# All 64 projections placed in the neighbour search of an adaptive graph convolution, kept as f32 until the mixing

### What does this kernel compute?

```python
def _ada_gcn(xn, weight, bias):                    # xn: N, B, L
    x_norm = xn / jnp.maximum(jnp.linalg.norm(xn, axis=-1, keepdims=True), 1e-12)
    mean_sim = jnp.einsum('nbl,mbl->nm', x_norm, x_norm) / B
    k = max(int(N * 0.3), 1)
    _, idx = jax.lax.top_k(mean_sim, k + 1)
    ...
    A = jnp.where(mask, mean_sim, jnp.zeros((), mean_sim.dtype))   # k neighbours of each node, not itself
    deg = A.sum(axis=0)
    dinv = jnp.where(deg > 0, jax.lax.rsqrt(deg), jnp.zeros((), deg.dtype))
    An = dinv[:, None] * A * dinv[None, :]
    xw = jnp.einsum('nbl,lo->nbo', xn, weight)     # weight: the input adj, 128 x 128
    out = jnp.einsum('sd,sbl->dbl', An, xw) + bias
    return out

h = jnp.maximum(_layernorm(x, axis=-1), 0.0)
x = x + _L0_gnn_ref(h, adj, L0_gnn_bias)
```

### What does the change do?

All 64 projections are made before the mixing. ScalarE copies each from PSUM, unscaled, as plain f32 over the two f16 halves of its own batch, whose bytes it fills exactly. In the mixing VectorE scales it by the node norms (now held in PSUM) into a ring of four, ScalarE rounds the high half into place, and GpSimd subtracts the low half, four batches ahead of the mixing. Only the first four high and low halves come before mixing, and mixing starts once all projections are copied and the whole adjacency is split. The scaling and splitting of the weight is placed ahead of the last group's unit vectors, and two projections ahead of the last group of the Gram. A small copy on VectorE in the last three rounds of the first phase is dropped.

```diff
+        norm_scale = cross[:, 2 * P:4 * P].rearrange("p (b c) -> p b c", c=NC)
+        def project_bank(b):
+            return bank[b % 2] if b < 4 else (bank[0], bank[1], gram[0], gram[2])[b % 4]
+        def xw_whole(b):
+            return parts[:, b].rearrange("p h n -> p (h n)").bitcast(f32)
...
-            for b in range(EARLY):
...
+            for b in range(AHEAD):
                 xw_lo_part(b, b % 4)
-            with pool.Fori(0, 5) as p:
+            with pool.Fori(0, 7) as p:
                 for i in range(8):
-                    xw_lo_part(p * 8 + i + EARLY, (i + EARLY) % 4)
+                    xw_lo_part(p * 8 + i + AHEAD, (i + AHEAD) % 4)
                     add_x(p * 8 + i, i)
...
+            def keep_xw(b):
+                act.wait_ge(xw_ready, b + 1)
+                nc.scalar.activation(xw_whole(b), project_bank(b)[:], ACT.Copy).then_inc(xw_kept, 1)
...
-            def early_scale(b):
-                act.wait_ge(xw_ready, b + 1)
-                if b >= 4:
-                    act.wait_ge(xw_lo, b - 3)
-                for c in range(NC):
-                    last = nc.scalar.activation(wide[:, b % 4, c * P:(c + 1) * P], bank[b % 2][:, c * P:(c + 1) * P],
-                                                ACT.Copy, scale=node_norm[:, b, c:c + 1])
-                last.then_inc(early_wide, 1)
...
+            nc.scalar.activation(norm_scale, node_norm[:], ACT.Copy, scale=NORM_SCALE).then_inc(norm_scaled, 1)
+            for b in range(4, B):
...
+                if COPIED_AN <= b < COPIED_AN + NC:
+                    act.wait_ge(an_wide, b - COPIED_AN + 1)
+                    nc.scalar.activation(an_hi[:, b - COPIED_AN], sim[:, b - COPIED_AN],
+                                         ACT.Copy).then_inc(an_hi_ready, 1)
+                if b >= COPIED_HI:
+                    xw_hi_part(b - COPIED_HI, (b - COPIED_HI) % 4)
+                keep_xw(b)
+            for b in range(B - COPIED_HI, AHEAD):
+                xw_hi_part(b, b % 4)
...
-                elif live:
-                    add_eps = nc.vector.tensor_copy(power[:, i % 4, var_cols], power[:, (i - 1) % 4, var_cols])
...
+            dve.wait_ge(norm_scaled, 1)
             def scale_by_norm(b, i):
-                dve.wait_ge(xw_ready, b + 1)
-                dve.wait_ge(xw_lo, b - 3)
+                dve.wait_ge(xw_kept, b + 1)
+                if i >= 4:
+                    dve.wait_ge(xw_lo, b - 3)
                 nc.vector.tensor_tensor(
-                    wide[:, i % 4].rearrange("p (c l) -> p c l", c=NC), bank[i % 2][:].rearrange("p (c l) -> p c l", c=NC),
-                    node_norm[:, b, :].unsqueeze(2).to_broadcast([P, NC, P]), ALU.mult).then_inc(xw_wide, 1)
+                    wide[:, i % 4].rearrange("p (c l) -> p c l", c=NC), xw_whole(b).rearrange("p (c l) -> p c l", c=NC),
+                    norm_scale[:, b, :].unsqueeze(2).to_broadcast([P, NC, P]), ALU.mult).then_inc(xw_wide, 1)
...
+            def project(b):
+                if b >= 8:
+                    pe.wait_ge(xw_kept, b - 3)
+                elif 2 <= b < 6:
+                    pe.wait_ge(xw_kept, b - 1)
...
             pe.wait_ge(wide_ready, B)
+            pe.wait_ge(w_split_ready, 1)
+            for b in range(FIRST):
+                project(b)
             first_half(NG + 4, NG + 4)
...
+            for b in range(4, PROJECTED_FLAG):
+                project(b)
...
+            pe.wait_ge(xw_kept, B)
+            pe.wait_ge(an_hi_ready, NC)
+            pe.wait_ge(an_ready, NC)
+            for b in range(MIX_BANKS):
+                mix(b, b)
+            with pe.Fori(1, B // 4) as p:
                 for i in range(4, 8):
-                    second_half(p * 4 + (i - 4), i)
-            with pe.Fori((B - EARLY) // 4, B // 4) as p:
-                for i in range(B - EARLY, B - EARLY + 4):
-                    mix(p * 4 + (i - (B - EARLY)), i)
+                    mix(p * 4 + (i - 4), i)
```

More of the change, by code:

```diff
@@ L57, in adaptive_gcn_block @@
     SEGS = 4
[L58 to L62, removed]
+    FIRST = 2
+    PROJECTED_FLAG, PROJECTED_DEG, PROJECTED_ROW = 40, 45, 48
+    COPIED_STD, COPIED_DEG, COPIED_AN, COPIED_HI = 5, 45, 52, 62
+    AHEAD = 4
     MIX_BANKS = 4
@@ L188, in adaptive_gcn_block @@
         w_max_ready = sem("w_max_ready")
+        w_first_max = sem("w_first_max")
         w_row_ready = sem("w_row_ready")
@@ L216, in adaptive_gcn_block @@
         xw_ready = sem("xw_ready")
-        early_wide = sem("early_wide")
+        xw_kept = sem("xw_kept")
         xw_wide = sem("xw_wide")
@@ L318, in _ @@
                 first_half(q, q)
-            pool.wait_ge(norm_kept, NG)
-            nc.gpsimd.tensor_scalar_mul(node_norm[:], node_norm[:], NORM_SCALE).then_inc(norm_scaled, 1)
             pool.wait_ge(diagonal_full, 1)
@@ L343, in add_x @@
                 nc.gpsimd.tensor_tensor(y, y, x_ring[:, u, j, :], ALU.add).then_inc(added, 1)
-            for b in range(EARLY):
[L346 to L350, removed]
+            for i in range(2):
+                pool.wait_ge(kept_first, i + 1)
+                nc.gpsimd.tensor_tensor(adjacency_lo[:, i], adjacency[:, i], upper_half(adjacency, i),
+                                        ALU.subtract).then_inc(kept_split, 1)
+            for b in range(AHEAD):
                 xw_lo_part(b, b % 4)
-            with pool.Fori(0, 5) as p:
+            with pool.Fori(0, 7) as p:
                 for i in range(8):
-                    xw_lo_part(p * 8 + i + EARLY, (i + EARLY) % 4)
+                    xw_lo_part(p * 8 + i + AHEAD, (i + AHEAD) % 4)
                     add_x(p * 8 + i, i)
-            for b in range(40, B - G):
-                if b + EARLY < B:
-                    xw_lo_part(b + EARLY, (b + EARLY) % 4)
+            for b in range(56, B - G):
+                if b + AHEAD < B:
+                    xw_lo_part(b + AHEAD, (b + AHEAD) % 4)
                 add_x(b, b)
@@ L415, in _, with xw_hi_part @@
                 first_half(q, q)
+            def keep_xw(b):
+                act.wait_ge(xw_ready, b + 1)
+                nc.scalar.activation(xw_whole(b), project_bank(b)[:], ACT.Copy).then_inc(xw_kept, 1)
+            def xw_hi_part(b, k):
+                act.wait_ge(xw_wide, b + 1)
+                nc.scalar.activation(parts[:, b, 0, :], wide[:, k], ACT.Copy).then_inc(xw_hi, 1)
+            for b in range(FIRST):
+                keep_xw(b)
             act.wait_ge(gram_done, 1)
@@ L421, in _ @@
             nc.scalar.activation(sim[:, 0, P:N], gram[0][:, P:N], ACT.Copy, scale=SIM_SCALE).then_inc(act_evac, 1)
-            act.wait_ge(norm_scaled, 1)
-            def early_scale(b):
-                act.wait_ge(xw_ready, b + 1)
-                if b >= 4:
-                    act.wait_ge(xw_lo, b - 3)
-                for c in range(NC):
-                    last = nc.scalar.activation(wide[:, b % 4, c * P:(c + 1) * P], bank[b % 2][:, c * P:(c + 1) * P],
-                                                ACT.Copy, scale=node_norm[:, b, c:c + 1])
-                last.then_inc(early_wide, 1)
[L434 to L441, removed]
+            for b in range(FIRST, 4):
+                keep_xw(b)
             act.wait_ge(turned, 2)
@@ L446, in _ @@
             nc.scalar.activation(sim[:, 3, 0:3 * P], cross[:, 0:3 * P], ACT.Copy).then_inc(lower_full, 1)
-            for b in range(1, EARLY):
-                if b == EARLY_STD:
+            act.wait_ge(norm_kept, NG)
+            act.wait_ge(lower_full, 2)
+            nc.scalar.activation(norm_scale, node_norm[:], ACT.Copy, scale=NORM_SCALE).then_inc(norm_scaled, 1)
+            for b in range(4, B):
+                if b == COPIED_STD:
                     act.wait_ge(row_means, 1)
                     nc.scalar.activation(row_std[:], row_mean[:, :, 1], ACT.Sqrt).then_inc(row_std_ready, 1)
-                if b == EARLY_DEG:
+                if b == COPIED_DEG:
                     act.wait_ge(deg_taken, 1)
                     nc.scalar.activation(deg_root[:], deg[:], ACT.Sqrt).then_inc(deg_root_ready, 1)
[L454 to L460, removed]
+                if COPIED_AN <= b < COPIED_AN + NC:
[4 more added lines that the diff above has]
+                    xw_hi_part(b - COPIED_HI, (b - COPIED_HI) % 4)
+                keep_xw(b)
+            for b in range(B - COPIED_HI, AHEAD):
+                xw_hi_part(b, b % 4)
             def scale_and_bias(b, i):
@@ L470, in second_half @@
             def second_half(b, i):
-                if i + EARLY < B:
-                    xw_hi_part(b + EARLY, (i + EARLY) % 4)
+                if i + AHEAD < B:
+                    xw_hi_part(b + AHEAD, (i + AHEAD) % 4)
                 scale_and_bias(b, i)
@@ L477, in _ @@
                 second_half(b, b)
-            with act.Fori(1, 5) as p:
+            with act.Fori(1, 7) as p:
                 for i in range(8, 16):
                     second_half(p * 8 + (i - 8), i)
-            for b in range(40, B - G):
+            for b in range(56, B - G):
```

(109 more changed lines are left out.)

### What does the profiler show before the change?

How to read it: one execution, slowest core, us unless ns; L and a number is a source line. 1 busy time by engine, 2 the same in 40 slices (tenths; PEclk the granted TensorE clock), 3 DMA queues, 4 the chain that set the end, 5 groups by cost and what they waited for, 6 DMA issues and landing times.

```text
span 402.2 us, 11269 instructions
## 1 busy us (share of the span) xinstructions
PE 359.5 (89%) x3254; PEld 239.6 (60%) x3254; DVE 197.8 (49%) x615; ACT 231.4 (58%) x446; POOL 298.8 (74%) x300
## 2 busy tenths in 40 slices
PE   1399999999999989652689999999999999999996
PEld 0378878788787868541545555555555555544442
DVE  5888878887787864899772222222222222100001
ACT  2999889898898742895564434433333334433330
POOL 0799999999999976476637977777777777754442
PEclk9999999999999989998599999999999999999999
DMA  6443342243232050000000746354544546476643
GB/s 215 157 137 128 108 153 104 104 145 116 104 115 93 1 205 7 0 2 2 2 1 33 230 157 208 117 197 134 179 155 157 160 153 178 135 255 200 198 150 137
DMA packets 26449, 50.61 MB, mean 126 GB/s; under 512 B 1728, under 2 KB 1856, under 8 KB 26432
## 3 DMA queue, kind: packets, MB, share of 16 engines
q1 hardware_dynamic: 26432, 50.40, 38.2%
HBM read 33.62 MB, written 16.78 MB: 125 GB/s over the span
## 4 chain that ended last, share of the span: by engine, by line
PE 82%; DVE 11%; ACT 3%; DMA 2%; issue 2%; SPq 0%; DVEq 0%
PE gram L991 10%; PE gram L993 10%; PE gram L992 10%; PE gram L893 9%; PE bank L862 7%; PE gram L898 5%; PE gram L900 5%; PE cross L895 4%; PE own_bank L993 3%; PE own_bank L991 3%; PE own_bank L992 3%; PE bank L931 2%; PE bank L932 2%; PE bank L933 2%; DMA x_ring<-in_x_dram 2%; DVE an_hi L665 2%
## 5 line engine op out<-in xcount | busy, mean ns | idle before, releaser
L333 POOL TENSOR_TENSOR parts<-wide,parts 128x512 f32 (+1 forms) x64 | 75.8, 1186 | 47.1 <-ACT parts L439 47.1
L343 POOL TENSOR_TENSOR h_ring<-h_ring,x_ring 128x512 f32<-128x512 f32 x62 | 78.5, 1267 | 24.5 <-ACT h_ring L467 24.5
L439 ACT ACTIVATE parts<-wide 128x512 f16<-128x512 f32 (+1 forms) x64 | 43.0, 675 | 78.5 <-DVE wide L823 78.5
L823 DVE TENSOR_TENSOR wide<-bank,node_norm 128x512 f32<-128x512 f32 x44 | 30.3, 691 | 109.8 <-PE bank L933 109.8
L893 PE MATMUL gram<-parts 128*128 (+4 forms) x256 | 77.3, 303 | 1.1
L302 POOL TENSOR_TENSOR parts<-wide,parts 128x512 f32 (+1 forms) x64 | 74.1, 1160 | 5.3 <-ACT parts L390 5.3
L297 POOL TENSOR_TENSOR squares_lo<-squares 128x512 f16<-128x512 f32 x64 | 66.6, 1041 | 11.8 <-ACT squares L384 11.8
L991 PE MATMUL gram<-an_hi,parts 128*128 128x512 f16 x180 | 68.2, 379 | 0.0
L992 PE MATMUL gram<-an_hi,parts 128*128 128x512 f16 x180 | 68.2, 379 | 0.0
L993 PE MATMUL gram<-an_lo,parts 128*128 128x512 f16 x180 | 68.2, 379 | 0.0
L895 PE MATMUL cross<-parts 128*128 (+1 forms) x256 | 56.6, 221 | 0.0
(11 more groups left out here) (153 smaller groups left out, 643.6 us busy)
## 6 DMA issues: line engine op xcount, KB each, us to landing
x_ring<-in_x_dram SPq DMA_DIRECT2D x63, 512.0 KB, 4.0
out_dram<-h_ring SPq DMA_DIRECT2D x31, 512.0 KB, 3.0
x_ring<-in_x_dram SPq DMA_DIRECT2D x2, 256.0 KB, 2.8
out_dram<-h_ring SPq DMA_DIRECT2D x2, 256.0 KB, 2.1
w<-in_adj_dram SPq DMA_DIRECT2D x1, 64.0 KB, 6.3
bias_t<-in_L_gnn_bias_dram SPq DMA_DIRECT2D x1, 0.5 KB, 6.4
```

The source lines that it names most:

```text
L333: nc.gpsimd.tensor_tensor(parts[:, b, 1, :], wide[:, k], parts[:, b, 0, :], ALU.subtract).then_inc(xw_lo, 1)
L343: nc.gpsimd.tensor_tensor(y, y, x_ring[:, u, j, :], ALU.add).then_inc(added, 1)
```

### What were the times without the change?

| what | value |
|---|---|
| time, median of 3 runs | 404.56 us |
| profiled execution: its own time, span | 404.17 us, 402.2 us |
| busy in the span: TensorE, VectorE, ScalarE, GpSimd | 359.5, 197.8, 231.4, 298.8 us |
| last matmuls of the Gram; first read of it | 161.75 us; 162.00 us |
| granted TensorE clock, 190 to 200 us; from 210 us on | 0.50; 1.00 |
| ScalarE, one 128x512 copy f32 to f16 (line 390) | 623 ns |
| loads and stores together, 340 to 380 us | 198 to 211 GB/s |

### Faster or slower?

Change in run time: -6.4%.

The changed kernel takes 378.31 us (median of 4 runs, 377.73 to 379.15) beside 404.02 us for the kernel before on the same chip: a ratio of 0.9364, 95% interval 0.934 to 0.9388, so 25.7 us less. The profiled execution took 379.15 us with a span of 377.2 us, where before it was 404.17 and 402.2 us.

What follows compares the result with a forecast made beforehand. TensorE was taken as the limit in the mixing: start near 205 us, 64 batches (163 us) to 368, tail of some 4 and 2.4 us to 375, GpSimd stalls to 377 us; range 369 to 387.

Steps and rivals of the forecast that it cites:

- The mixing without projections: In the mixing, 44 projections of about 0.73 us leave, 32 us less; 64 batches at 2.55 us take 163 us.
- The end of the Gram 3 us sooner: Ahead of the mixing, shorter VectorE operations and the dropped copy, less some 2 us, end the Gram about 3 us sooner.
- The start of the mixing near 205 us, set by the projections: After the Gram, about 60 projections (some 42 us) plus 3 us for first scale, split and subtract; mixing starts near 205 us.
- The quieter search: In the neighbour search GpSimd no longer splits, so four VectorE operations of 5.43 us near the first phase's end shrink.
- Stalls from GpSimd in the mixing: In the mixing, GpSimd's 2.43 us per batch, just under TensorE's 2.55, may add stalls: 377 us in place of 375.
- The rival that would have made the kernel slower: In the mixing, VectorE's scaling stretches GpSimd's operations to 1.55 us: 3.1 us per batch, kernel about 410 us; slower: chance 0.03.
- The total: The whole kernel takes 377 us, from 369 to 387, with a chance of 0.95 of being faster.
- the tail: Behind the last mixing batch, some 4 us more to the end of the span.
- the step from span to timed run: The timed run is longer than the profiled span by the usual 2.4 us.

### Why was the prediction right, and where it was not?

**The main cause.** The kernel got faster because 44 projections left a stretch where TensorE was the limit for one where it stood idle about half of the time. With these 44 put back into the mixing, and all else of the change kept, the kernel took 408.13 us, not 378.31; with 24 put back, 394.50 us. Each projection costs the mixing 0.67 us, and the mixing shrank from 195.4 to 166.0 us, for which it starts 4.4 us later. In the search TensorE was busy 21.2 us of the 40 from 160 to 200 us before, and all 40 after.

**The mixing without projections: right, with errors in size.** The forecast was 32 us less, from 0.73 us per projection; 29.5 us was measured, 44 x 0.67 us. The forecast of 2.55 us for a batch of 12 matmuls was also a little low: 165.96 / 64 = 2.59 us. Both came from counting the matmuls recorded in a window. One matmul lasts 0.38 us and the next starts 0.22 us behind it, so a window also counts some that began before it; that small error is multiplied by 44 or 64.

**The end of the Gram 3 us sooner: missed.** It was read at 161.87 us, 0.13 us sooner. The forecast took a 5.00 us copy on VectorE near the end of the first phase, which the change drops, as a gain of 5 us, less 2 us for what the change puts ahead of the Gram's end. With the copy alone left out of the kernel before, the last part of the first phase became 3.1 us shorter, and the kernel 2.35 us faster. In the changed kernel the two projections ahead of the last group should take some 2 x 0.67 us of that, which leaves 1.8 us; from the last shift of the layer norm to the first read of the Gram it is 22.97 us against 24.77, which agrees. The rest of the gap is no part of the change's tail: in this execution that shift was already 1.67 us later than before, of which the landing of the first load, at 7.86 against 6.83 us, may account for about one; the rest stays open.

**The start of the mixing near 205 us, set by the projections: the right path, missed by 3 us.** It was 207.98 us. The Gram's missing 3 us account for the difference: from the first read of the Gram to the mixing it took 46.1 us, where the forecast had 42 us for the projections and 3 us for what follows them. (Added up, its terms give 204 us and not 205.) The projections were the longer path. TensorE was busy from 160 to 200 us without a wait for VectorE: a flag from VectorE, for rows whose threshold is unsure, was ready 1.8 us before TensorE came to sum it at 188.32 us. VectorE in turn waited 2.1 us for TensorE's sums of the degrees. At the end the path goes through ScalarE, which copies the last 16 projections between the adjacency's roundings; the mixing's first matmul waited 1.45 us for its last copy. With 16 extra subtractions on GpSimd during the search, that flag came 6.0 us later and the mixing started 5.8 us later, but not one for one. The 1.8 us of slack took up part of the delay; TensorE waited 4.45 us, and behind that wait its granted clock was 0.50 from 194 to 196 us, which took 1.6 us more.

**The quieter search: right, and worth some 2 us by estimate.** The forecast had the four two-input VectorE operations become shorter without GpSimd beside them. They went from 5.43 to 2.73 us, and to 6.71 us when GpSimd was kept busy again, in a kernel that took 384.65 us. From the first read of the Gram to the flag, VectorE took 28.3 us before (162.00 to 190.25), 24.4 us after (161.87 to 186.31) and 30.8 us with the extra load (161.53 to 192.29). The operations that became shorter, 2.7 us in the four and 1.1 us in two on 128x4 elements, add up to the 3.8 us between before and after; less the 1.8 us of slack, the quiet moved the mixing by an estimated 2 us. No run measures that alone. The loaded kernel's 6.3 us is an upper side, since its load was heavier than that before the change and part of the time went to the lower clock.

**Stalls from GpSimd in the mixing: forecast as 2 us, absent.** TensorE waited for nothing from the first matmul of the mixing on, and GpSimd was busy 36.7 of the 40 us from 260 to 300 us. The rival that would have made the kernel slower, GpSimd's two operations stretched to 1.55 us by VectorE's scaling beside them, did not occur: 1154 and 1270 ns against 1157 and 1268 before. That scaling reads one operand from PSUM in both kernels; whether this spared GpSimd, no run shows, as none had both operands in SBUF.

**The total.** 377 us was close to 378.31 us, in part by luck, as errors cancelled. The mixing ended at 373.94 us, where the forecast had 368 (3 us from its start, 3 us from its length); against that the tail was 3.3 us and not 4, the step from span to timed run 2.0 and not 2.4 us (the forecast set the median of three runs against the span of another execution, 404.56 - 402.2), and the 2 us of stalls did not come. (The forecast's 368, 4 and 2.4 us add up to 374.4 us, which it rounded up to 375.) That gives the 379.15 us of the profiled execution, 0.8 us above the median.

### What carries over to other kernels?

Price work on a busy engine by the stretch in which it runs: the same 12 matmuls cost 0.67 us in the mixing, while moving 44 times 12 of them into the search put off the mixing's start by 2.6 us (from 205.4 us in the kernel with 44 projections put back to 208.0).

The way they get there has a price too. With 44 projections left in the mixing the rest of the change lost 4.5 us against the kernel before. The mixing began 1.9 us later than before, since it waited for the whole adjacency and for the first scaling, rounding and subtraction, which VectorE, ScalarE and GpSimd make behind it. Its first batch ran at half clock behind TensorE's idle stretches in the search, which took 2.5 us.

A delay on one of two chains counts only past its slack, but the wait that it causes can cost more than its own length. With the extra subtractions on GpSimd, 1.8 us of VectorE's 6.0 us vanished in slack, and TensorE lost 1.6 us behind its wait at a granted clock of 0.50. So look at the clock behind every new wait of TensorE.

### What did the runs show of the hardware?

A VectorE operation with both inputs in SBUF can be slowed by GpSimd, even a tiny one. VectorE's timeline in the changed kernel, then in the kernel with 16 subtractions in a row on GpSimd:

```profile
169.62 0.16 DVE L677 SCALAR_TENSOR_TENSOR move<-count,per_count 128x4 f32<-128x4 f32 x1
```

```profile
169.74 1.16 DVE L681 SCALAR_TENSOR_TENSOR move<-count,per_count 128x4 f32<-128x4 f32 x1
170.94 0.16 DVE L683 SCALAR_TENSOR_TENSOR theta<-move,theta 128x4 f32<-128x4 f32 x1
```

Beside the subtractions the operation on 128x4 elements took 1.16 us in place of 0.16, while the one right behind it kept its 0.16 us. Each of the four on 128x512 elements took 1.7 us in place of 0.68. The counting pass just before, with one such input, kept its 0.75 us. The Trainium skill, "SBUF — State Buffer", section "SBUF: two separate sides", states that VectorE and GpSimd share one pair of ports, held by one operation at a time, for VectorE when it has two inputs in SBUF or a fast mode that uses two ports. The trace agrees, with 1.16 us against 0.16 for two inputs and 0.75 us in both kernels for one.

The wait may last longer than one GpSimd operation. The small VectorE copy that the change drops took 5.00 us in one round of the kernel before, and 0.17 and 1.14 us in the two rounds behind it. The long one ended just as GpSimd reached the end of a run without gaps. GpSimd's timeline in the kernel before:

```profile
137.85 0.22 POOL L307 TENSOR_TENSOR node_norm<-power,inv 128x8 f32 x1
138.01 1.05 POOL L297 TENSOR_TENSOR squares_lo<-squares 128x512 f16<-128x512 f32 x1
139.01 1.17 POOL L302 TENSOR_TENSOR parts<-wide,parts 128x512 f32 x1
140.12 1.05 POOL L297 TENSOR_TENSOR squares_lo<-squares 128x512 f16<-128x512 f32 x1
141.12 1.17 POOL L302 TENSOR_TENSOR parts<-wide,parts 128x512 f32 x1
142.23 0.21 POOL L307 TENSOR_TENSOR node_norm<-power,inv 128x8 f32 x1
143.36 1.04 POOL L297 TENSOR_TENSOR squares_lo<-squares 128x512 f16<-128x512 f32 x1 [0.91 <-ACT squares L384]
```

The copy started at 137.31 us and ended at 142.31 us. That the copy got no turn between these operations is argued from the times; no run isolates it. With the copy left out, the kernel before took 2.35 us less.
